# Grouped-query attention: rounding the weights to their high halves on GpSimd instead of VectorE

**Profiler page.** One profiled execution on the slowest core, in us unless ns is written; L12 is line 12 of the kernel. 1 busy time (PEld: TensorE's weight loads), 2 busy tenths in 40 slices (PEclk: granted clock), 3 DMA queues, 4 the chain that ended last, 5 costly groups with the idle time before them and its releaser, 6 DMA issues. The chain is left out here.

```text
span 2667.3 us, 37374 instructions
## 1 busy us (share of the span) xinstructions
PE 2276.0 (85%) x13232; PEld 1649.9 (62%) x13232; DVE 1506.6 (56%) x3187; ACT 1169.6 (44%) x3027; POOL 948.2 (36%) x720
## 2 busy tenths in 40 slices
PE   6899999999977967775558857679999998899998
PEld 5787878788756842232446634466666664677776
DVE  3344444444453279998666464368889897522223
ACT  3565566556655256664530033135555555311112
POOL 4434333523203226665010010124444443455553
PEclk8999999999998979989668877689999999899999
DMA  2101010100004000000010001400000000222221
GB/s 83 40 17 40 25 40 17 40 25 19 14 14 151 1 5 1 1 0 7 1 64 2 3 18 68 173 18 1 1 1 1 1 1 1 98 95 83 93 85 56
DMA packets 20333, 93.65 MB, mean 35 GB/s; under 512 B 3314, under 2 KB 4338, under 8 KB 15778
## 3 DMA queue, kind: packets, MB, share of 16 engines
q1 hardware_dynamic: 20148, 91.26, 9.8%
HBM read 89.15 MB, written 2.10 MB: 34 GB/s over the span
## 5 line engine op out<-in xcount | busy, mean ns | idle before, releaser
L741 DVE TENSOR_TENSOR gqa_out_t_lo<-bank,gqa_out_t_hi 128x256 fp32r<-128x256 f32 x128 | 54.3, 425 | 306.7 <-ACT gqa_out_t_hi L643 306.7
L1114 PE MATMUL bank<-ssm_read_out,ident 128*128 128x512 f32 x256 | 153.0, 690 | 66.9 <-POOL ssm_read_out L1212 56.3
L1212 POOL TENSOR_TENSOR ssm_read_out<-ssm_state,ssm_c_row 128x512 f32<-128x512 f32 x128 | 167.3, 1307 | 94.0 <-DVE ssm_state L1313 89.8
L2307 POOL TENSOR_TENSOR mla_queries_t<-mla_queries_t,mla_rotated 64x256 f32<-64x256 f32 x128 | 92.7, 724 | 248.1 <-DVE mla_rotated L2351 248.1
L2467 POOL TENSOR_TENSOR moe_w_lo<-moe_weights,moe_w_hi 128x1536 fp32r<-128x1536 f32 x40 | 139.9, 3497 | 104.9 <-DVE moe_w_hi L2601 104.9
L629 ACT ACTIVATE gqa_scores<-gqa_scores,gqa_denominators 128x128 f32<-128x128 f32 (+1 forms) x256 | 102.7, 448 | 147.9 <-DVE gqa_denominators L733 147.9
L259 PE MATMUL bank<-ident,norm_normed 128*128 128x128 f32 x256 | 56.0, 402 | 121.6 <-ACT norm_normed L234 121.4
L1313 DVE TENSOR_TENSOR_SCAN ssm_state<-ssm_decay,bank 128x512 f32<-128x512 f32 x128 | 155.3, 1214 | 2.2 <-ACT ssm_decay L1196 1.6
L400 POOL TENSOR_TENSOR gqa_q_sq<-gqa_q_t 128x512 f32<-128x512 f32 x64 | 66.7, 1043 | 249.0 <-ACT gqa_q_t L598 246.3
L2274 ACT ACTIVATE mla_probs_t<-bank 128x384 f32<-128x384 f32 x128 | 62.8, 490 | 190.1 <-PE bank L2201 190.0
L2222 PE MATMUL bank<-mla_w_value_out,mla_out_t 128*128 128x512 f32 x256 | 143.5, 644 | 0.0
(11 more groups left out here) (393 smaller groups left out, 6993.2 us busy)
## 6 DMA issues: line engine op xcount, KB each, us to landing
moe_weights<-in_w SPq DMA_DIRECT2D x40, 768.0 KB, 4.2
gqa_weights<-in_Wqkv SPq DMA_DIRECT2D x8, 1536.0 KB, 6.5
gqa_weights<-in_Wo SPq DMA_DIRECT2D x8, 1024.0 KB, 4.9
mla_w_out<-in_w_out SPq DMA_DIRECT2D x8, 1024.0 KB, 7.0
mix_w_qkv<-in_Wqkv SPq DMA_DIRECT2D x3, 1024.0 KB, 5.0
mla_w_q_up_t<-in_w_q_up_nope_t SPq DMA_DIRECT2D x2, 1536.0 KB, 8.3
ffn_down_int<-in_down SPq DMA_DIRECT2D x11, 256.0 KB, 2.7
ffn_gate_int<-in_gate SPq DMA_DIRECT2D x4, 688.0 KB, 5.9
```

Source lines behind the costliest of these rows:

```text
L1114: nc.tensor.matmul(bank[Y + i][:], ident[:], hc[:, u % READS, :], start=(n == 0), stop=(n == STATES - 1)).then_inc(S["y_mm"], 1)
L1212: nc.gpsimd.tensor_tensor(hc[:, u % READS, :], hs[:, u % SCANS, :], c_row[:, (u // 2) % CS, :], ALU.mult).then_inc(S["read"], 1)
L2307: nc.gpsimd.tensor_tensor(out, out, rot[L:P, i % 2, :], ALU.add).then_inc(S["q_add"], 1)
```

**Timings so far.**

| what | value |
|---|---|
| time, median of 3 runs | 2670.51 us (2664.26 to 2672.71) |
| the profiled execution's own time | 2669.05 us |
| its span | 2667.3 us |
| TensorE busy, share of the span | 2276.0 us, 85% |
| VectorE busy | 1506.6 us, 56% |
| ScalarE busy | 1169.6 us, 44% |
| GpSimd busy | 948.2 us, 36% |
| TensorE in 336 to 420 us, within the layer | busy 80.19 of 84.00 us |
| VectorE, ScalarE, GpSimd in the same stretch | 36.94, 51.95, 32.34 us |

**Task.**

```python
# H, HKV, HD = 32, 8, 128, G = H // HKV = 4
q = (x @ Wq.T).reshape(b, s, H, HD).transpose(0, 2, 1, 3)
k = (x @ Wk.T).reshape(b, s, HKV, HD).transpose(0, 2, 1, 3)
v = (x @ Wv.T).reshape(b, s, HKV, HD).transpose(0, 2, 1, 3)
q = _rmsnorm(q, q_norm_w)
k = _rmsnorm(k, k_norm_w)
qg = q.reshape(b, HKV, G, s, HD)
scores = jnp.einsum('bkgqd,bksd->bkgqs', qg, k) / math.sqrt(HD)
...
bias = jnp.where(rel > 0, NEG_INF, slopes[:, :, None, None] * rel)
attn = jax.nn.softmax(scores + bias[None], axis=-1)
out = jnp.einsum('bkgqs,bksd->bkgqd', attn, v)
out = out.reshape(b, H, s, HD).transpose(0, 2, 1, 3).reshape(b, s, H * HD)
return out @ Wo.T
```

**Modification.** GpSimd does both the cast and the subtraction of a group's weights. VectorE's casts go, and with them its waits for the loads and for the earlier groups' matmuls that freed the buffers; GpSimd now makes these waits. The first small cast moves from VectorE's unit 0 to GpSimd's place behind the first squares of the second group.

```diff
--- before.py
+++ after.py
@@ -372,12 +372,20 @@
 
         @block.gpsimd
         def _(pool):
-            def qkv_low(g):
+            def split_qkv(g):
+                pool.wait_ge(S["w"], 16 * 2 * g)
+                pool.wait_ge(S["q_mm"], G * NH2 * g)
+                pool.wait_ge(S["kv_mm"], NT * g)
+                nc.gpsimd.tensor_copy(w_hi[:], stage[:]).then_inc(S["w_hi"], 1)
                 pool.wait_ge(S["w_hi"], g + 1)
                 nc.gpsimd.tensor_tensor(w_lo[:], stage[:], w_hi[:].bitcast(FP32), ALU.subtract).then_inc(
                     S["w_lo"], 1)
 
-            def out_low(g):
+            def split_out(g):
+                pool.wait_ge(S["w"], 16 * min(2 * g + 3, 2 * GROUPS))
+                if g:
+                    pool.wait_ge(S["y_mm"], NT * g)
+                nc.gpsimd.tensor_copy(wo_hi[:], stage[:, 0:WO]).then_inc(S["wo_hi"], 1)
                 pool.wait_ge(S["wo_hi"], g + 1)
                 nc.gpsimd.tensor_tensor(wo_lo[:], stage[:, 0:WO], wo_hi[:].bitcast(FP32),
                                         ALU.subtract).then_inc(S["wo_lo"], 1)
@@ -405,17 +413,17 @@
                                             ALU.subtract).then_inc(S["q_sq"], 1)
 
             squares(0, range(G * NH2))
-            qkv_low(1)
+            split_qkv(1)
             for g in range(GROUPS):
                 if g + 1 < GROUPS:
                     biases(g + 1)
                 if g + 1 < GROUPS:
                     squares(g + 1, (0,))
-                out_low(g)
+                split_out(g)
                 if g + 1 < GROUPS:
                     squares(g + 1, range(1, G * NH2))
                 if g + 2 < GROUPS:
-                    qkv_low(g + 2)
+                    split_qkv(g + 2)
 
         def unit(u):
 
@@ -425,7 +433,6 @@
         ALL = GROUPS * UNITS
 
         Q, SSQ, KTR, TAIL = NT // 2, NT // 2 + 2, NT // 2 + G * NH2, NT // 2 + G * NH2 + 3
-        SPLIT_OUT, SPLIT_QKV = AHEAD + 3, TAIL - 2
 
         def output_of(v):
 
@@ -671,19 +678,6 @@
             dve.wait_ge(S["kw0"], 2)
             nc.vector.tensor_tensor(kw[:], nw[:, 0:1], nw[:, 1:2], ALU.mult).then_inc(S["kw"], 1)
 
-            def split_qkv(g):
-                dve.wait_ge(S["w"], 16 * max(2 * g, 1))
-                if g:
-                    dve.wait_ge(S["q_mm"], G * NH2 * g)
-                    dve.wait_ge(S["kv_mm"], NT * g)
-                nc.vector.tensor_copy(w_hi[:], stage[:]).then_inc(S["w_hi"], 1)
-
-            def split_out(g):
-                dve.wait_ge(S["w"], 16 * min(2 * g + 3, 2 * GROUPS))
-                if g:
-                    dve.wait_ge(S["y_mm"], NT * g)
-                nc.vector.tensor_copy(wo_hi[:], stage[:, 0:WO]).then_inc(S["wo_hi"], 1)
-
             def project(g, step):
                 b = g % 2
                 if step == Q + 1:
@@ -700,8 +694,6 @@
                     if n >= 2:
                         dve.wait_ge(S["ssq"], n - 1)
                     nc.vector.tensor_copy(q_sq_hi[:, n % 2, :], q_sq[:]).then_inc(S["sq_hi"], 1)
-                if step == SPLIT_QKV and g + 1 < GROUPS:
-                    split_qkv(g + 1)
                 if step == TAIL:
                     dve.wait_ge(S["root"], 2 * g + 2)
                     nc.vector.reciprocal(qinv[:, b, :], qinv[:, b, :]).then_inc(S["inv"], 1)
@@ -767,8 +759,6 @@
                 if u < ALL:
                     g = u // UNITS
                     bias_and_max(u)
-                    if u == 0 or (g and u % UNITS == SPLIT_OUT):
-                        split_out(g)
                     if g + 1 < GROUPS:
                         project(g + 1, u % UNITS)
                 if 0 <= u - AHEAD - 1 < ALL:
```

**Estimate beforehand.** TensorE was taken to bound the attention layer. Plus 3.6 us in six groups, plus 1.4 and 1.5 us at the start, less perhaps 3 us returned, gave plus 3.5 us: 2673 us, between 2665 and 2681.

**Effect.** About level: a run takes 0.38% more time than it did.

The kernel with the change took 2676.24 us (median of 20 runs, 2670.84 to 2680.08), the kernel before, run beside it 20 times, 2665.18 us. The ratio is 1.0038, with a 95% interval of 1.0029 to 1.0046: about 10 us slower by the ratio, 11.1 us by the medians. The profiled execution has a span of 2674.4 us, 7.1 us more than before. The attention layer ends in it with the first normalisation of the layer's output at 807.7 us, where it was 798.2 us: 9.5 us later. So the loss lies in this layer. What follows has the same instructions in both kernels and took 2.4 us less in this one execution.

What follows compares the result with a forecast made beforehand.

Steps and rivals of the forecast that it cites:

- No gain from VectorE's freed time at the end of a group: End of a group: ScalarE's sequence sets TensorE's 1.67 us wait; VectorE's 1.75 us cast lies in slack, no gain counted.
- The large cast costs nothing in a steady group: End of a group: GpSimd's 2.74 us cast starts earlier, since it was waiting for VectorE; the low half comes no later.
- The small cast in the middle of a group, 0.6 us each: Mid-group: cast starts 1.2 us earlier but lasts 1.8 us, so squares slip 0.6 us; six groups cost 3.6 us.
- The start, forecast as plus 1.4, plus 1.5 and minus 3 us: Layer's start: low weights' wait grows 1.4 us, squares delayed 1.5 us; freed VectorE waits, last group included, return perhaps 3 us.
- VectorE's freed waits at the start and in the last group give back perhaps 3 us: Start and last group: waits VectorE no longer makes were to return perhaps 3 us.
- The rival of casts that stretch while VectorE works, 2685 us: Mid-group: GpSimd's casts stretch on shared buffers, seven groups lose 2 us each, 2685 us; no chance of its own.
- the case that was given 0.16: Whole kernel: the change makes it slower by over 0.3%, chance 0.16.

**Why the prediction was right in a steady group and short at the start.**

The kernel became about 10 us slower, and its attention layer ends 9.5 us later, mainly because GpSimd works in one order and the cast of the output weights (the small one) now stands there ahead of the squares that TensorE needs next. In each of six steady groups, the second to the seventh, TensorE's wait for these squares grew from 0.45 to 1.27 us, and a group takes 92.66 instead of 91.91 us: 0.75 us each, 4.5 us in all. Once, at the layer's start, the wait grew from 1.26 to 3.21 us and also let TensorE's clock fall. The start's 5.1 us and the six groups' 4.5 us make up the layer's loss; the large cast has a small part in the start alone, 1.57 us with it alone on GpSimd. With the small cast alone back on VectorE a group took 91.86 us and the kernel 2669.57 us, against 2665.57 us for the kernel before beside it; with the large cast alone back a group still took 92.66 us and the kernel 2677.33 us.

- **No gain from VectorE's freed time at the end of a group: right.** The forecast read that VectorE's 1.75 us cast ended 0.87 us before VectorE could go on, since ScalarE's high half came later. With the cast gone VectorE idled 2.53 us and TensorE waited the same 1.67 us.
- **The large cast costs nothing in a steady group: right.** GpSimd had been waiting 5.34 us for VectorE there and now starts at once. With the small cast back on VectorE and the large one left on GpSimd, a group took 91.86 us, no more than before.
- **The small cast in the middle of a group, 0.6 us each: right in kind, 0.75 us measured.** The forecast was 1.8 us of cast less 1.2 us of earlier start. Measured in the first of these six groups, against VectorE's preceding copy of the output: the subtraction of the first squares started 1.13 us earlier, the cast took 1.90 us, and the second squares started 0.85 us later.
- **The start, forecast as plus 1.4, plus 1.5 and minus 3 us, so about nothing: wrong, plus 5.1 us.** This is the term that failed: it counted the two later ends nearly right, left out what TensorE's clock adds to them, and set a return against them that did not come. Followed along TensorE in the two traces: the second group's projection starts 1.18 us later (1.4 forecast); by the next scores that is 1.94 us, while the clock in 82 to 86 us was 0.58 instead of 0.95, and 1.75 us remain of it by the second squares. The second squares then come another 1.95 us later (1.5 forecast), and by the first output copy, at 125.77 instead of 120.71 us, 1.4 us more are gone, with the clock at 0.68 and 0.89 instead of 1.00. With that one small cast and its subtraction moved into GpSimd's idle time, ahead of the first squares, the start took 4.7 us less and the kernel 2669.07 us; the 4.7 us include the wait of 1.26 us that the kernel before had too.
- **"VectorE's freed waits at the start and in the last group give back perhaps 3 us": wrong, hardly anything came back.** VectorE no longer waited 6.08 us for a load, but TensorE's two waits for ScalarE's copies there stayed at 1.12 and 0.47 us, and the last group took 83.56 us, where it had taken 83.65 us. Time that an engine with slack no longer spends waiting is no gain, which the forecast had argued for one cast and forgotten for the other.
- **The rival of casts that stretch while VectorE works, 2685 us: did not come.** GpSimd's casts took 2.74 to 2.75 us and 1.89 to 1.90 us throughout.
- **The range and the chances: inside, in part by luck.** 2676.24 us lies inside 2665 to 2681, but this range was laid around a median of 2670.51 us of three runs, where twenty gave 2665.18 us. As a change, plus 3.5 us was forecast (on 2670.51 us that is 2674 us; the forecast says 2673) and 11.1 us came by the medians: a start value 5.3 us too high hid most of the miss. The ratio of 1.0038 (1.0029 to 1.0046) lies just beyond 0.3%, in the case that was given 0.16, and its interval touches that line.

What stays open: the layer's loss in the traces is 9.5 us and the medians differ by 11.1 us; runs of one kernel spread over 7 to 13 us, so the remaining 1.6 us are not placed. That the 0.75 us of a steady group would also go away with another place in GpSimd's order was not tried; for them only the cast's engine was shown to matter. GpSimd's longest idle time, 28.8 us up to 198.69 us in the first of the six groups, could not be used as the first group's was: TensorE reads the buffer that the cast fills until 200.14 us. From then GpSimd idles until 203.38 us, so a cast of 1.90 us would fit there, an estimate from these times.

**What to carry to other kernels.**

Moving work to an idle engine is decided by what stands behind it in that engine's order, not by its share of busy time: look for the next instruction that another engine waits for, and put the work into idle time ahead of it in which its buffers are free. Work taken off an engine pays only if nothing else ends as late as that work did; follow the wait one releaser further before counting a gain. A wait that grows on TensorE can cost most of its growth a second time through the clock (1.4 us behind 1.95 us here).

**What the runs showed of the hardware.**

In one place VectorE's large cast held GpSimd up. While it ran in the kernel before, GpSimd's subtraction of a 128x512 tile took 2.71 us:

```profile
69.52 2.71 POOL L404 TENSOR_TENSOR gqa_q_sq_lo<-gqa_q_sq,gqa_q_sq_hi 128x512 fp32r<-128x512 f32 x1 [0.54 <-DVE gqa_q_sq_hi L702]
```

With the cast on GpSimd the same one took 1.26 us:

```profile
69.35 1.26 POOL L412 TENSOR_TENSOR gqa_q_sq_lo<-gqa_q_sq,gqa_q_sq_hi 128x512 fp32r<-128x512 f32 x1 [0.54 <-DVE gqa_q_sq_hi L696]
```

With the large cast put back it took 2.71 us again. The Trainium skill, "GPSIMD Engine Reference", section "8. Key points", says that GpSimd shares its interfaces to the on-chip memory SBUF with VectorE, with contention when a VectorE instruction runs in a 2-port performance mode or has two inputs in SBUF. This trace agrees that one VectorE instruction held GpSimd up, by 1.45 us for a cast of 1.75 us; in which mode the cast ran it does not show. So the second group's low weights came only 1.2 us later: 2.74 us of cast were added to GpSimd's order, and 1.45 us went from the subtraction ahead of it.

Rounding a column of 128 values to its high half took 0.57 ns on VectorE (1.75 us for 3,072) and 0.89 ns on GpSimd (2.74 us), a factor of 1.6, and 0.93 ns in the small cast (1.90 us for 2,048).

TensorE's mean granted clock in 118 to 122 us was 0.68 with the change, where a wait of 3.21 us ended at 119.99 us, and 0.64 with the large cast put back, where a wait of 3.22 us ended at 117.71 us. It was 1.00 in the kernel before and with the small cast put back, where the same wait was 1.26 us.
